# A fused vision-transformer layer: threshold tests placed between the expert matmuls, expert weights and indices fetched in another order, and QK products split in two

### Which function is being tuned?

```
h = layernorm(cls ++ (patches(x) @ W.T + b) + pos) * gamma + beta       # 64 images, 197 tokens, 192 channels
h = h + attention(layernorm(h))                                         # 12 heads, rotary, causal
t = layernorm(h).reshape(12608, 192)
# common set: 4 experts 192 -> 768 -> 192, gelu; every token takes its best expert
# a token is dropped where its rank by pmax in its expert is >= capacity (12608 / 4)
common = sum_e (route_c == e) * (gelu(t @ W1c[e] + b1c[e]) @ W2c[e] + b2c[e]) * scale_c
unique = sum_e (route_u == e) * (gelu(t @ W1u[e] + b1u[e]) @ W2u[e] + b2u[e]) * scale_u
out = h + common + dropped * unique
```

### What was edited?

1. Attention: `qk(t=0)`, `qk(t=1)`, each of six matmuls, become `qk_heads` (eight matmuls, both halves, after the rounded rows alone) and `qk_rests` (four matmuls, after the rests).
2. Common: no test stands ahead of the first tile (`EARLY = 0`), so tests go on two tiles longer. A tile's odd test stands on TensorE behind the first third of layer 1 instead of ahead of it, the even one behind the first third of layer 2; VectorE's order is changed to suit. The rows of a tile are loaded one tile earlier.
3. Expert 0's weights are loaded into buffers shared with attention's (patch weights, x parts, n1 parts) during attention's last steps; tile 0 then loads none where its expert is 0.
4. The first weights of unique are fetched in four parts, at tiles 41, 43, 45 and 47, instead of whole at 41 and 43.
5. Unique: weights and biases are asked for behind the index load of two tiles later instead of one; layer-1 biases go between the two weight loads, on a semaphore of their own.

```diff
-EARLY = 4
+EARLY = 0
...
+                    if s.n == IMAGES + 3:
+                        for t in range(2):
+                            sp.wait_ge(emb_done[t], IMAGES)
+                        sp.wait_ge(v_done, IMAGES)
+                        sp.wait_ge(chunk_out, 16 * QE)
+                        sp.dma_start(w0[0][:, 0:Q1 * 2 * WC]..., w_parts[0:Q1]...).then_inc(tails_in, 16)
+                        sp.dma_start(w0[1][:, 0:Q2 * 2 * WC]..., w_parts[Q1:QE]...).then_inc(tails_in, 16)
...
+                def qk_heads(at):
...
+                    wait(pe, n1hi_done, at, 1, 1)
+                    for t in range(2):
+                        wait(pe, emb_sum[t], at, 1, 2, IMAGES)
+                        for c in range(2):
+                            x_, out_ = n1t[0][:, c, t * T:(t + 1) * T], q_bank[t][0:T, 0:2 * C]
+                            pe.matmul(out_, x_, whi[:, c, QK], start=(c == 0), stop=False, skip_group_check=True)
+                            pe.matmul(out_, x_, wlo[:, c, QK], start=False, stop=False, skip_group_check=True)
+
+                def qk_rests(at):
...
+                    bank_over(pe, at, "N1T")
+                    for t in range(2):
+                        for c in range(2):
+                            mm = pe.matmul(q_bank[t][0:T, 0:2 * C], n1t[1][:, c, t * T:(t + 1) * T], whi[:, c, QK],
+                                           start=False, stop=(c == 1), skip_group_check=True)
+                        mm.then_inc(qk_done[t], 1)
...
                 def body(k):          # common, SyncE
-                    load_rows(tile(k))
+                    if k > 0:
+                        load_rows(tile(k + 1))
+                    else:
+                        for n in range(2):
+                            load_rows(n)
...
                 def body(k):          # common, TensorE
                     turn(tile(k - 1))
+                    layer1(tile(k - 2), 0)
                     test(k, 1)
...
-                    layer1(tile(k - 2), 0)
                     layer1(tile(k - 2), 1)
                     layer1(tile(k - 2), 2)
+                    layer2(tile(k - 3), 0)
                     test(k, 0)
-                    layer2(tile(k - 3), 0)
                     layer2(tile(k - 3), 1)
                     layer2(tile(k - 3), 2)
...
                 def body(k):          # common, VectorE
+                    x_lo(tile(k - 1))
                     test(k, 1, narrow)
-                    x_lo(tile(k - 1))
                     test(k, 0, count_above)
                     late(2 * (k - LATE))
                     parts(tile(k - 2), 0)
                     parts(tile(k - 2), 1)
                     parts(tile(k - 2), 2)
                     test(k, 0, narrow)
+                    test(k + 1, 1, count_above)
                     late(2 * (k - LATE) + 1)
                     result(tile(k - 3))
-                    test(k + 1, 1, count_above)
...
-                def weights1(tile):   # unique, SyncE
+                def fetch(tile):
...
                         .then_inc(w1_loaded[p], 16)
...
+                    since(sp, gelu, tile, 3, -3)
+                    sp.dma_start(b1b[p][:], ..., cond=new).then_inc(b1_loaded[p], 16)
                     since(sp, l2, tile, 1, -1)
                     sp.dma_start(w2b[p]..., cond=new).then_inc(w2_loaded[p], 16)
...
                     since(sp, ydone, tile, 1, -1)
-                    sp.dma_start(b1b[p][:], ..., cond=new).then_inc(bias_loaded[p], 16)
                     for n in range(2):
-                        sp.dma_start(b2b[p][:, n, :], ..., cond=new).then_inc(bias_loaded[p], 16)
+                        sp.dma_start(b2b[p][:, n, :], ..., cond=new).then_inc(b2_loaded[p], 16)
...
                 def body(tile):
                     indices(tile(0))
-                    weights1(tile(1))
-                    weights2(tile(1))
-                    biases(tile(1))
+                    fetch(tile(2))
```

More of the change, by code:

```diff
@@ L199, in program @@
         started[:] = [sem("started")]
+        w0 = [sb("w1_first", [128, 2 * KIN * ROWS + 4 * ROWS], F32R), sb("w2_first", [128, 2 * KIN * C], F32R)]
         plan = dict(keys=sb("keys", [T, EXPERTS, NT]), hot_u=sb("hot_u", [T, EXPERTS, NT]),
@@ L210, in program @@
         used = attention(nc, sb, sem, psum, x, w_emb, tok_rows, pos, gamma, beta, w_qk, w_v, w_proj, w_router, b_router,
-                  turns, tri, ident, w_experts, lower, valid, identity, expert_in, sorted_rows, w_parts, plan)
+                  turns, tri, ident, w_experts, lower, valid, identity, expert_in, sorted_rows, w_parts, plan, w0)
         first = unique_first(sb)
-        common(nc, sb, sem, psum, identity, plan, used, first, expert_in, sorted_rows, unique_list, w_parts, b1, b2, out)
+        common(nc, sb, sem, psum, identity, plan, used, w0, first, expert_in, sorted_rows, unique_list, w_parts, b1, b2, out)
         unique(nc, sb, sem, psum, identity, first, plan["tables"][:, COLUMNS:2 * COLUMNS], unique_list, expert_in, w_parts,
@@ L218, in attention @@
 def attention(nc, sb, sem, psum, x, w_emb, tok_rows, pos, gamma, beta, w_qk, w_v, w_proj, w_router, b_router,
-              turns, tri, ident, w_experts, lower, valid, identity, expert_in, sorted_rows, w_parts, plan):
+              turns, tri, ident, w_experts, lower, valid, identity, expert_in, sorted_rows, w_parts, plan, w0):
     with ExitStack() as own:
@@ L233, in attention @@
         first = buf("first", [1, 1])
-        wemb = [buf("wemb_hi", [128, KIN, C], F32R), buf("wemb_lo", [128, KIN, C], F32R)]
+        wemb = [w0[1][:, i * KIN * C:(i + 1) * KIN * C].rearrange("p (k c) -> p k c", k=KIN) for i in range(2)]
         table = buf("tok_table", [T, 2, C])
@@ L249, in attention @@
         x_in = buf("x_in", [128, KIN, ROWS])
-        x_hi, x_lo = buf("x_hi", [128, KIN, ROWS], F32R), buf("x_lo", [128, KIN, ROWS], F32R)
+        x_hi, x_lo = (w0[0][:, i * KIN * ROWS:(i + 1) * KIN * ROWS].rearrange("p (k t) -> p k t", k=KIN) for i in range(2))
         xs = buf("xs", [T, 2, C])
@@ L259, in attention @@
         n1 = buf("n1", [T, 2, C])
-        n1t = [buf(f"n1t_{a}", [128, 2, ROWS], F32R) for a in ("hi", "lo")]
+        n1t = [w0[0][:, 2 * (KIN + i) * ROWS:2 * (KIN + i + 1) * ROWS].rearrange("p (c t) -> p c t", c=2) for i in range(2)]
         roped = [buf(f"roped{i}", [T, 2, 2 * C]) for i in range(2)]
@@ L270, in attention @@
         p0 = [p[0:T] for p in p0_all]
+        tail = p0_all[0][:].rearrange("p a b -> p (a b)")[:, 0:2 * ROW].rearrange("p (n c) -> p n c", n=2)
         raw = p0_all[0][0:CH].rearrange("p a b -> p (a b)")[:, 0:2 * (4 * C + ALL_E)].rearrange("p (c n) -> p c n", c=2)
@@ L517, in step @@
                     load_x(i(-1))
+                    if s.n == IMAGES + 3:
[3 more added lines that the diff above has]
+                        sp.wait_ge(chunk_out, 16 * QE)
+                        sp.dma_start(w0[0][:, 0:Q1 * 2 * WC].bitcast(F32).rearrange("p (q n) -> p q n", q=Q1),
+                                     w_parts[0:Q1].rearrange("q p n -> p q n")).then_inc(tails_in, 16)
+                        sp.dma_start(w0[1][:, 0:Q2 * 2 * WC].bitcast(F32).rearrange("p (q n) -> p q n", q=Q2),
+                                     w_parts[Q1:QE].rearrange("q p n -> p q n")).then_inc(tails_in, 16)
                     store_qk(i(2))
@@ L536, in _ @@
                 sp.wait_ge(chunk_out, 16 * ALL_E * QE)
-                sp.wait_ge(tails_in, 16 + 16 * EXPERTS)
+                sp.wait_ge(tails_in, 16 + 16 * EXPERTS + 32)
                 for i in range(HELD):
@@ L577, in n1_turn @@
                     turn(n1, n1t_done)
-                def qk(at, t):
+                def qk_heads(at):
                     if at is None:
                         return
[L582 to L590, removed]
+                    first_image(at, w_ready, 5)
+                    first_image(at, pad_set, 6)
+                    wait(pe, n1hi_done, at, 1, 1)
[6 more added lines that the diff above has]
+                def qk_rests(at):
+                    if at is None:
+                        return
+                    bank_over(pe, at, "N1T")
[4 more added lines that the diff above has]
+                        mm.then_inc(qk_done[t], 1)
                 def v(at):
@@ L757, in step @@
                     scores_t(i(6), 3)
-                    qk(i(2), 0)
-                    qk(i(2), 1)
+                    qk_heads(i(2))
+                    qk_rests(i(2))
                     for quad in range(QUADS):
@@ L800, in patches_hi @@
                     wait(act, emb_done[1], at, 1, 0)
-                    act.copy(x_hi[:].rearrange("p k t -> p (k t)"),
+                    act.copy(x_hi.rearrange("p k t -> p (k t)"),
                              x_in[:].rearrange("p k t -> p (k t)")).then_inc(xhi_done, 1)
                 act.wait_ge(wemb_loaded, 16)
-                act.copy(wemb[0][:], raw_emb).then_inc(emb_split, 1)
+                act.copy(wemb[0], raw_emb).then_inc(emb_split, 1)
```

(80 more changed lines are left out.)

1 line of the change is left out of this document (removed).

### Where does the old version spend its time?

The page is one execution under the profiler, slowest core; times in us unless marked ns, Lnnn a source line. Parts: engine busy times, 40 slices in busy tenths (PEclk is TensorE's granted clock), DMA queues, the critical chain, the costliest instruction groups (busy, mean ns, idle before and its releaser), DMA issues. The chain is left out here.

```text
span 2069.5 us, 52707 instructions
## 1 busy us (share of the span) xinstructions
PE 1754.6 (85%) x17731; PEld 1576.4 (76%) x17731; DVE 1494.3 (72%) x3795; ACT 1120.3 (54%) x2261; POOL 1221.7 (59%) x1653
## 2 busy tenths in 40 slices
PE   2689999999999999999999998357889998986874
PEld 2578787778778887888788876247889998976774
DVE  3478888888888888889888974466696664544443
ACT  2256666666666666666666664123456664644433
POOL 3356667777777777777777763401126666543444
PEclk9789999999999999999999995568899999998887
DMA  2345556666666666666666643461223768315350
GB/s 77 111 119 149 143 168 193 183 184 189 195 182 182 190 192 184 183 193 195 185 179 190 195 131 106 148 236 43 61 69 120 252 240 312 127 50 153 62 142 5
DMA packets 156451, 321.62 MB, mean 155 GB/s; under 512 B 40617, under 2 KB 98194, under 8 KB 156204
## 3 DMA queue, kind: packets, MB, share of 16 engines
q1 hardware_dynamic: 130508, 277.68, 44.2%
q0 software_dynamic: 25696, 40.79, 7.5%
HBM read 358.51 MB, written 124.48 MB: 233 GB/s over the span
## 5 line engine op out<-in xcount | busy, mean ns | idle before, releaser
L1062 DVE TENSOR_REDUCE s_row_max<-psum 100x4 f32<-100x800 f32 (+2 forms) x320 | 282.1, 899 | 17.9 <-PE psum L635 16.4
L883 ACT ACTIVATE s_p_k<-psum 100x800 f32<-100x800 f32 (+2 forms) x320 | 240.2, 774 | 79.2 <-PE psum L663 79.2
L1277 POOL TENSOR_TENSOR s_rstd<-s_var_eps,s_minus_half 100x2 f32<-100x2 f32 x192 | 137.2, 715 | 235.2 <-DVE s_var_eps L1007 232.2
L1621 POOL DMA_INDIRECT out_rows<-s_c_y,s_c_idx_out x106 | 107.0, 1009 | 259.6 <-DVE s_c_y L1817 226.5
L177 PE MATMUL psum<-s_wemb_hi,s_x_hi 128*100 128x192 f32 x768 | 205.5, 268 | 36.5 <-DVE s_x_lo L957 34.1
L1312 POOL TENSOR_SCALAR_AFFINE_SELECT s_p_k<-s_p_k 100x400 f32<-100x400 f32 (+2 forms) x320 | 194.1, 617 | 71.1 <-DVE s_xs L994 37.1
L177 PE MATMUL psum<-s_w_hi,s_n1t_hi 128*100 128x384 f32 (+1 forms) x512 | 161.7, 316 | 54.6 <-DVE s_n1t_lo L1026 54.3
L1800 DVE TENSOR_TENSOR s_c_act_lo<-s_c_act,s_c_act_hi 128x512 fp32r<-128x512 f32 x159 | 109.1, 692 | 127.9 <-ACT s_c_act_hi L1775 124.5
L179 PE MATMUL psum<-s_wemb_hi,s_x_lo 128*100 128x192 f32 x768 | 199.8, 260 | 0.0
L178 PE MATMUL psum<-s_wemb_lo,s_x_hi 128*100 128x192 f32 x768 | 199.3, 259 | 0.0
L1706 PE MATMUL psum<-s_c_w,s_c_act_hi 128*128 128x384 f32 x636 | 188.0, 364 | 8.5 <-DVE s_c_y L1817 8.4
(11 more groups left out here) (254 smaller groups left out, 6087.2 us busy)
## 6 DMA issues: line engine op xcount, KB each, us to landing
s_c_w<-w_parts SPq DMA_DIRECT2D x53, 1536.0 KB
s_c_w<-w_parts SPq DMA_DIRECT2D x53, 1152.0 KB
s_x_in<-in_x SPq DMA_DIRECT2D x64, 600.0 KB, 5.7
s_u_w<-w_parts SPq DMA_DIRECT2D x19, 1536.0 KB
s_q_stack<-qk_dram SPq DMA_DIRECT2D x384, 75.0 KB, 2.6
s_k_stack<-qk_dram SPq DMA_DIRECT2D x384, 75.0 KB, 2.6
s_c_rows<-sorted_rows SPq DMA_DIRECT2D x53, 452.0 KB, 3.5
expert_in<-s_packed SPq DMA_DIRECT2D x64, 353.1 KB
```

The lines of the kernel that those rows point to most:

```text
L883: ins = act.activation(dst.rearrange("p (s a) q -> p a s q", a=2), t_banks[:, :, at0:at0 + (b - a) * n].rearrange("p a (s q) -> p a s q", ...
L1062: ins = dve.tensor_reduce(rmax[at.u % 2][:, t, 0:HEADS].rearrange("p (a s) -> p a s", a=2)[:, :, a:b], s_banks[:, :, at0:at0 + (b - a) * n ...
L1277: pool.tensor_tensor(rstd[n][:], var_eps[n][:], half[:], ALU.pow).then_inc(root_done[n], 1)
```

### How long did it take before?

| | |
|---|---|
| time, median of 3 | 2064.91 us (2059.41 to 2067.2) |
| profiled execution | 2071.33 us, span 2069.5 us |
| TensorE, VectorE, ScalarE, GpSimd busy | 85%, 72%, 54%, 59% |
| 200 to 1200 us (53 images): TensorE busy, granted clock | 934.56 of 1000 us, 1.00 |
| last sort scatter of attention issued, first row load of common | 1337.13 us, 1347.72 us |
| first layer-1 matmul of common | 1366.08 us |
| 1400 to 1450, 1450 to 1500 us: TensorE matmuls, granted clock | 232 and 253, 0.80 |
| 1600 to 1650 us (common, tests over): TensorE matmuls, granted clock | 386, 1.00 |
| 1850 to 2070 us (unique): granted clock in its stretches | 0.80 to 0.90 |

### Faster or slower?

Change in run time: -3.4%.

The changed kernel takes 1991.34 us (median of 4, 1989.76 to 1993.24) against 2062.16 us before (median of 4, 2058.0 to 2067.2): a ratio of 0.9656, 95% interval 0.9629 to 0.9683, or 71 us less. The two profiled executions lie 81.5 us apart (spans of 2069.5 and 1988.0 us), since the profiled execution of before (2071.33 us) lies 9 us above its median.

What follows compares the result with a forecast made beforehand. The prediction took TensorE to bound most of the run, with each changed place a hand-over between engines. Its terms, 5 + 10 + 28 + 15 = 58 us off 2065, gave 2007 us, range 1965 to 2042 us.

Steps and rivals of the forecast that it cites:

- two main gains: Common's tests, 28 us, and the unique stage, 15 us.
- two terms of 15 us in sum: Attention, 5 us, and the earlier first layer-1 matmul of common, 10 us.
- Attention, 5 us expected: QK products: eight head matmuls cover TensorE's 0.87 us wait per image, but the wait mostly moves elsewhere; 5 us gained.
- the turn of q and k: Attention: where TensorE's wait at the QK products, 46.3 us in 53 images, should mostly move.
- The earlier start of common, 10 us expected: Common: without four tests ahead and with weights already there, the first layer-1 matmul comes 10 us sooner.
- The tests, 28 us expected: Common: most of TensorE's 36.6 us of waits for VectorE's counts goes, less some given back; 28 us gained.
- something for VectorE's load: Common: two more tiles with tests and VectorE's own load take back some of the 36.6 us.
- the clock was named and put at nothing: Common: the clock, 0.80 in the stretch with tests, may rise; no time given for it.
- Unique, 15 us expected: Unique: part of TensorE's 46.2 us for gathered rows and ScalarE's 22.0 us for biases goes; 15 us gained.
- VectorE's waits for scatters stay: Unique: VectorE's waits for scatters remain after the change, which helped hold the stage's gain to 15 us.

### Why was the prediction right, and where its terms were wrong?

The forecast was 58 us less (2007 us), made up of 5 us in attention, 10 for an earlier start of the common stage, 28 for its tests and 15 for the unique stage; the change took off 71 us (2062.2 to 1991.3 us). The main cause is two hand-overs that were taken out of in-order lists. In the unique stage the load of a tile's index list no longer stands behind waits for weight buffers: with that alone put back the kernel took 2031.4 us, 40 us more. In the common stage the threshold tests stand behind a third of a layer's matmuls instead of ahead of the layer: with that alone put back it took 2032.7 us, 41 us more. Two smaller terms are the layer-1 bias of unique between the weight loads (11 us, 2002.2 us with it put back) and, against the gain, the row loads of common one tile ahead (20 us: without them 1971.3 us). 40 + 41 + 11 - 20 makes 72 us, next to the 71 measured, but this is not as close as it looks. The kernel before took 2065.2 us beside these four and 2062.2 us beside the changed one; by the ratios to it the four are 36, 37, 7 and 24 us and make 57. About 3 us each of the 11 and the 20 also lie in stages whose code was the same. The two main causes stand either way, the exact split does not.

That the forecast of 58 us came near is partly luck. Its two main gains were rightly placed but together 37 to 49 us too small, two terms of 15 us in sum brought next to nothing, and the loss of about 20 us was not in it.

Point by point:

- Attention, 5 us expected: none is seen. The prediction held that the 0.87 us that TensorE waited per image ahead of the QK products was not on the path that sets a step, since that path runs beside them through VectorE, GpSimd and ScalarE. It was right: with the old order put back TensorE waited 45.8 us there in 53 images, and the kernel took 1995.4 us, the same within its interval (about 7 us to either side, so a few us are not excluded, and 30 to 50 are). Where the wait went was only half right: not to the turn of q and k (18.8 us before in the same stretch, 19.0 after) but to the V products, which wait 22.2 us for ScalarE to empty their bank.
- The earlier start of common, 10 us expected: the first layer-1 matmul did come sooner (8.7 us behind the first row load instead of 18.4), but it was worth nothing. With four tests ahead of the first tile again it came at 16.4 us, and tile 10 was still finished 119.0 us behind the row load, against 120.7. The step that failed is that time saved ahead of the first tile is time saved: the second tile then took 16.8 us instead of 8.4, with ScalarE waiting up to 9.5 us for biases. With the early start kept and the tests put back to their old places, tile 10 was finished 162.2 us behind the row load, against 163.0 in the kernel before.
- The tests, 28 us expected, 41 measured: the mechanism was right and the size was off. Only 36.6 us of TensorE's waits were priced, less something for VectorE's load; the clock was named and put at nothing. All of the waits for the tests, to the last one, were 42.6 us before and 13.9 us after, so the waits alone give 28.7 us, about the 28 forecast, and the mis-sized term is the clock. In 120 us of the stage with tests ahead of the layers TensorE waited 29.7 us for counts and a matmul took 0.167 us; with tests inside the layers it waited 8.2 us and a matmul took 0.133 us, at a mean granted clock of 0.96 instead of 0.79 (1.00 is 2.4 GHz, 0.50 is 1.2 GHz). For 60 matmuls per tile that is 2.0 us by the clock, beside 2.7 us by waits (29.7 us over 9.1 tiles less 8.2 us over 13.5, at 60 matmuls a tile). The Trainium skill, in TensorE: Matmul & The Clock Gate, section HAM oscillation, says that a wait of TensorE between bursts of matmuls lowers the clock of the work behind it. The trace agrees (0.79 with such waits, 0.96 with fewer), and goes further: the page's case has longer waits, for transfers, and here they were about 3.0 us, once in a tile.
- Unique, 15 us expected, 40 and 11 measured: the step that failed was "VectorE's waits for scatters stay". They were 52.4 us before and 4.9 us after, and 58.7 us with the order of the fetches alone put back: a consequence of the same late gathers, not a second limit. SyncE stood in waits for a weight buffer (8.1 us between two issues that took 1.7 us without the wait) although that tile's load was then skipped, and the next index load stood behind it, so every second tile took 13 to 16 us instead of 7.4. The clock came with it here too: 0.86 before (1870 to 1995 us), 0.98 after (1838 to 1926 us), each eleven tiles. The Trainium skill, in DMA: Bandwidth & Descriptors, section Anatomy of one DMA, says that a semaphore wait happens on the issuing sequencer and not on the DMA engines. That section is on DMAs issued by GpSimd; SyncE's list agrees, since its next issues came only behind those 8.1 us.
- Not in the prediction: the give-back. Asking for rows one tile ahead with the same five row buffers means waiting for a result one tile later. In SyncE's list the weights and biases of a new expert stand behind that wait. From tile 23 on ScalarE then waited 33.7 us for biases behind the weights and 25.5 us more at the same instruction for what the profile does not name, against 22.6 and 8.0 us with the row load put back, and tiles 23 to 52 took 243.1 us against 228.9 (231.2 in the kernel before).

What stays open: the preload of expert 0's weights during attention and the parted fetch of unique's first weights were not tried alone. The three tiles around the parted fetch took 35.8 us against 37.1 before, but 30.8 us where the rows were loaded as before, so the parted fetch may be worth some 6 us that the row load hides. That is argued and not shown. Nor is it shown why the hold-up in unique struck every second tile and not each. The two large changes were each put back alone and not together, so how far they overlap is open.

### What carries over to other kernels?

In a list that one engine works in order, look for waits that stand ahead of what others need next, even where the work behind the wait is skipped; moving the small, early-needed item (an index load, a count) ahead of them, or long work ahead of the item that waits, was worth more here than the waits that it removed, because the clock came back too. Asking "a tile ahead" is no gain by itself: with the same number of buffers the load waits for the same older tile's end, but one tile sooner in the list, and whatever stands behind it pays. A wait of the busiest engine is worth its time only if no path around it is as long; here the path through the other engines, read before the change was made, gave the answer.

### What did the runs show of the hardware?

With waits of about 3.0 us, one in a tile of 12 to 14 us, and no other idle time of TensorE, the mean granted clock was 0.79 in 1380 to 1500 us, in the kernel before and with the tests put back. With the tests inside the layers it was 0.96 at 12.0 us of idle time in these 120 us, and 1.00 at 5.8 us with four tests ahead of the first tile. A skipped load costs SyncE 0.07 us of issue, but some 2 us pass between an index load and the next weight issue (1906.56 to 1908.62 us), so six DMA issues, with what stands between them, go on through the whole tile (1906.56 to 1914.44 us). Where an expert changes, the DMA engines were full in the changed kernel: 395 GB/s at a share of 1.04 in 1573 to 1581 us. The tiles there (24 and 25) took over 8 us in every run, where others take 7.5.
